# Rotary attention in twelve interleaved steps a group, with the outputs in quarters

### Which function is being tuned?

```python
qkv = x @ W_qkv
q, k, v = jnp.split(qkv, 3, axis=-1)
q, k, v = (reshape(q), reshape(k), reshape(v))      # b, heads, t, 8
q = _apply_rope(q, cos, sin)
k = _apply_rope(k, cos, sin)
att = jnp.einsum('bhqd,bhkd->bhqk', q, k) * scale
att = jnp.where(causal[None, None], att, -jnp.inf)
att = jax.nn.softmax(att, axis=-1)
out = jnp.einsum('bhqk,bhkd->bhqd', att, v)
out = out.transpose(0, 2, 1, 3).reshape(b, t, c)
return out @ W_proj
```

### What was edited?

The list becomes twelve steps a turn. A step has one pack, then none to two score units (a unit is one head and one query tile, sixteen a group), and in given steps one of the other tasks. The outputs come in four quarters, one for each key tile, in steps 5 to 8. The row maxima follow the units one by one, so four of them stand ahead of the addition of the maxima instead of two. Keys come in step 4, queries in step 7, the ending of the last sequence in steps 2 and 11. VectorE copies the queries in both versions. The matmuls and elementwise operations themselves are the same.

```diff
-UNITS, PACKS, PT_COLS = 8, 12, 5120
+UNITS, PACKS, PT_COLS = 16, 12, 5120
...
+            units_at = (2, 2, 1, 2, 1, 1, 2, 1, 1, 2, 1, 0)
             for n in range(-2, last + 1):
                 b, g = divmod(n, NG)
-                for i in range(4):
-                    first = (n - 1, 9) if i == 0 else (n, 3 * i - 3)
-                    packs = [(first[0], first[1] + k) for k in range(3)] if 0 <= first[0] < last else []
-                    for pack in packs[0:2]:
-                        yield "pack", pack
...
+                ending = 1 <= b < B and g > 0
+                u = 0
+                for step in range(PACKS):
+                    at = PACKS * n + step - 3
+                    if 0 <= at < PACKS * last:
+                        yield "pack", divmod(at, PACKS)
+                        if at % 4 == 3:
+                            yield "cut", (at // PACKS, at % PACKS // 4)
                     if 0 <= n + 1 < last:
-                        yield "scores", (n + 1, i, 0)
...
+                        for _ in range(units_at[step]):
+                            yield "unit", (n + 1, u)
+                            u += 1
+                    if step == 1 and 0 <= n < last:
                         yield "maxima", (n,)
...
-                    if i in (1, 2) and 0 <= n - 1 < last:
-                        yield "outputs", (n - 1, i - 1)
-                    if i == 1 and 0 <= n + 2 < last:
-                        yield "keys", (n + 2,)
-                    if i == 2 and 0 <= n + 2 < last:
-                        yield "queries", (n + 2,)
...
+                    if step == 4 and 0 <= n + 2 < last:
+                        yield "keys", (n + 2,)
+                    if step in (5, 6, 7, 8) and 0 <= n - 1 < last:
+                        yield "outputs", (n - 1, step - 5)
+                    if step == 7 and 0 <= n + 2 < last:
+                        yield "queries", (n + 2,)
...
-                def scores(n, i, p):
...
+                def unit(n, u):
+
+                    j, qt = u % 4, 3 - u // 4
+                    if u == 0:
                         pe.wait_ge(s_kd, n + 1)
                         pe.wait_ge(s_qd, n + 1)
...
+                    if UNITS * n + u >= 4:
+                        pe.wait_ge(s_m, UNITS * n + u - 3)
+                    rows = slice(32 * j, 32 * j + 32)
+                    mm(psum[j][:, 0:P * (qt + 1)], qaug[rows, n % 2, P * qt:P * qt + P],
+                       kaug[rows, n % 3, 0:P * (qt + 1)], start=True, stop=True, skip_group_check=True).then_inc(s_s, 1)
...
-                def outputs(n, half):
+                def outputs(n, kt):
...
-                    pe.wait_ge(s_cut, 4 * n + (1, 4)[half])
-                    for kt in ((0,), (1, 2, 3))[half]:
-                        for j in range(4):
...
+                    pe.wait_ge(s_cut, 4 * n + (1, 2, 4, 4)[kt])
+                    for j in range(4):
+                        o = (512 * j, 2048 + 512 * j, 4096 + 256 * j, 2048 + 512 * j + 384)[kt]
+                        ins = mm(psum[6][32 * j:32 * j + 32, P * kt:T], vaug[:, kt, 4 * g + j, :],
+                                 pT[:, n % 2, o:o + T - P * kt], start=(kt == 0), stop=(kt == TB - 1))
```

More of the change, by code:

```diff
@@ L331, in rope_order @@
                     projects.setdefault(early(NG * (b - 1) - 3 + i), []).append((b, i))
+            units_at = (2, 2, 1, 2, 1, 1, 2, 1, 1, 2, 1, 0)
             for n in range(-2, last + 1):
                 b, g = divmod(n, NG)
-                for i in range(4):
-                    first = (n - 1, 9) if i == 0 else (n, 3 * i - 3)
-                    packs = [(first[0], first[1] + k) for k in range(3)] if 0 <= first[0] < last else []
-                    for pack in packs[0:2]:
-                        yield "pack", pack
-                    if 0 <= n + 1 < last:
-                        yield "scores", (n + 1, i, 0)
[L341 to L346, removed]
-                        yield "maxima", (n,)
[L348 to L351, removed]
-                    if i in (1, 2) and 0 <= n - 1 < last:
-                        yield "outputs", (n - 1, i - 1)
-                    if i == 1 and 0 <= n + 2 < last:
-                        yield "keys", (n + 2,)
-                    if i == 2 and 0 <= n + 2 < last:
-                        yield "queries", (n + 2,)
-                    if i == 0:
+                ending = 1 <= b < B and g > 0
[6 more added lines that the diff above has]
+                            yield "cut", (at // PACKS, at % PACKS // 4)
+                    if 0 <= n + 1 < last:
+                        for _ in range(units_at[step]):
+                            yield "unit", (n + 1, u)
+                            u += 1
+                    if step == 1 and 0 <= n < last:
+                        yield "maxima", (n,)
+                    if step == 2:
                         for which in projects.get(n - 1, []):
@@ L361, in rope_order @@
                                 yield "project_high", which
-                    if i == 0 and 1 <= b < B and g > 0:
-                        yield "end", (b - 1, 2 * g - 2)
-                    if i == 3:
+                        if ending:
+                            yield "end", (b - 1, 2 * g - 2)
+                    if step == 3 and g == 0 and 2 <= b < B:
+                        yield "stats", (b - 2,)
+                    if step == 4 and 0 <= n + 2 < last:
[4 more added lines that the diff above has]
+                        yield "queries", (n + 2,)
+                    if step == 10:
                         for which in projects.get(n, []):
@@ L368, in rope_order @@
                             yield "values", (b,)
[L369 to L372, removed]
+                    if step == 11 and ending:
+                        yield "end", (b - 1, 2 * g - 1)
             yield "stats", (B - 2,)
@@ L631, in pack @@
                     ins.then_inc(s_st, 1)
-                def scores(n, i, p):
-                    u, qt = UNITS * n + 2 * i + p, 3 - i
-                    if i == 0 and p == 0:
+                def unit(n, u):
+                    j, qt = u % 4, 3 - u // 4
+                    if u == 0:
                         pe.wait_ge(s_kd, n + 1)
                         pe.wait_ge(s_qd, n + 1)
[L639 to L644, removed]
+                    if UNITS * n + u >= 4:
[3 more added lines that the diff above has]
+                       kaug[rows, n % 3, 0:P * (qt + 1)], start=True, stop=True, skip_group_check=True).then_inc(s_s, 1)
                 def maxima(n):
-                    pe.wait_ge(s_m, 2 * UNITS * (n + 1))
+                    pe.wait_ge(s_m, UNITS * (n + 1))
                     take(7, s_q2, n + 1)
@@ L652, in maxima @@
                     ins.then_inc(s_mt, 1)
-                def outputs(n, half):
+                def outputs(n, kt):
                     b, g = divmod(n, NG)
-                    if half == 0:
+                    if kt == 0:
                         pe.wait_ge(s_vd, b + 1)
                         take(6, s_o, n + 1)
-                    pe.wait_ge(s_cut, 4 * n + (1, 4)[half])
-                    for kt in ((0,), (1, 2, 3))[half]:
-                        for j in range(4):
[L664 to L667, removed]
+                    pe.wait_ge(s_cut, 4 * n + (1, 2, 4, 4)[kt])
[3 more added lines that the diff above has]
+                                 pT[:, n % 2, o:o + T - P * kt], start=(kt == 0), stop=(kt == TB - 1))
+                    if kt == TB - 1:
                         ins.then_inc(s_pv, 1)
@@ L677, in end @@
                             bank = i
-                            pe.wait_ge(s_m, 2 * UNITS * NG * B)
+                            pe.wait_ge(s_m, UNITS * NG * B)
                         else:
@@ L699, in rope_attention @@
                 units = dict(
-                    project=project, values=project_values, pack=pack, scores=scores, maxima=maxima,
+                    project=project, values=project_values, pack=pack, unit=unit, maxima=maxima,
                     outputs=outputs, end=end, keys=lambda n: spread(n, 2, s_kps, s_kd),
@@ L897, in pack, with outputs @@
                     A(pT[:, n % 2, at:at + w], psum[4 + m % 2][:, 0:w], ACT.Exp, scale=SCALE).then_inc(s_p, 1)
-                def outputs(n, half):
-                    if half == 1:
+                def outputs(n, kt):
+                    if kt == TB - 1:
                         act.wait_ge(s_pv, n + 1)
@@ L1161, in project, with queries, unit @@
                     tt(rope[:, i], psum[bank][:], cc["sin"] if i % 2 else cc["cos"], ALU.mult).then_inc(s_qkr, 1)
[L1163 to L1177, removed]
+                def queries(n):
+                    dve.wait_ge(s_qps, n + 1)
+                    V.tensor_copy(qaug[:, n % 2], psum[7][:]).then_inc(s_qd, 1)
+                def unit(n_, u):
+                    k, j, qt = UNITS * n_ + u, u % 4, 3 - u // 4
+                    w, at = P * (qt + 1), 32 * j + MAX_ROW
```

(7 more changed lines are left out.)

### What does the profiler show before the change?

How to read it: one execution, slowest core, us unless ns; L and a number is a source line. 1 busy time by engine, 2 the same in 40 slices (tenths; PEclk the granted TensorE clock), 3 DMA queues, 4 the chain that set the end, 5 groups by cost and what they waited for, 6 DMA issues and landing times.

```text
span 1424.0 us, 17710 instructions
## 1 busy us (share of the span) xinstructions
PE 1208.4 (85%) x5537; PEld 885.0 (62%) x5537; DVE 1049.4 (74%) x2461; ACT 669.6 (47%) x1237; POOL 104.7 (7%) x113
## 2 busy tenths in 40 slices
PE   4999995888889887999985589999687736799997
PEld 4888873334444446888873478888543725588886
DVE  6788875655565526888878778888866886788887
ACT  3777761244444434777740156666200100466663
POOL 1000002222221111000001000000100020100000
PEclk9999997566686657999997769999998877699999
DMA  3312101000000001222200022221000000122111
GB/s 119 120 60 76 71 1 59 1 1 1 1 1 1 1 1 48 88 74 59 75 15 1 0 76 66 82 74 60 0 0 0 1 1 0 40 95 74 59 60 29
DMA packets 32838, 56.65 MB, mean 40 GB/s; under 512 B 2340, under 2 KB 24264, under 8 KB 28552
## 3 DMA queue, kind: packets, MB, share of 16 engines
q1 hardware_dynamic: 32648, 55.61, 11.6%
q0 software_dynamic: 128, 0.26, 0.1%
HBM read 54.56 MB, written 1.31 MB: 39 GB/s over the span
## 4 chain that ended last, share of the span: by engine, by line
PE 78%; DVE 14%; ACT 5%; issue 1%; SPq 1%; DMA 0%; POOL 0%; ACTq 0%; DVEq 0%
PE psum_all L543 8%; PE psum_all L545 8%; PE psum_all L544 8%; PE psum_all L530 8%; PE psum_all L531 8%; PE psum_all L532 8%; PE psum_all L629 5%; PE psum_all L665 5%; PE psum_all L754 3%; ACT big L897 2%; DVE small L987 2%; PE psum_all L514 2%; PE psum_all L600 2%; PE psum_all L732 2%; PE psum_all L764 2%; PE psum_all L617 2%
## 5 line engine op out<-in xcount | busy, mean ns | idle before, releaser
L1096 DVE TENSOR_TENSOR bigr<-big,bigr 128x512 fp32r<-128x512 f32 x384 | 241.8, 685 | 0.0
L870 ACT ACTIVATE big<-psum_all,b1T 128x512 f32<-128x512 f32 x256 | 179.5, 701 | 85.0 <-PE psum_all L532 84.8
L872 ACT ACTIVATE big<-psum_all 128x512 f32<-128x512 f32 x256 | 159.6, 623 | 119.4 <-PE psum_all L532 119.2
L543 PE MATMUL psum_all<-bigr,w2h 128*128 128x512 f32 x512 | 202.3, 395 | 8.4 <-DVE bigr L1099 8.4
L530 PE MATMUL psum_all<-xTh,w1h 128*128 128x512 f32 x512 | 207.6, 405 | 0.0
L531 PE MATMUL psum_all<-xTl,w1h 128*128 128x512 f32 x512 | 205.8, 402 | 0.0
L532 PE MATMUL psum_all<-xTh,w1l 128*128 128x512 f32 x512 | 205.7, 402 | 0.0
L545 PE MATMUL psum_all<-bigr,w2l 128*128 128x512 f32 x512 | 200.1, 391 | 0.0
L544 PE MATMUL psum_all<-bigr,w2h 128*128 128x512 f32 x512 | 200.0, 391 | 0.0
L1176 DVE CUSTOM_DVE_ANT_0 masked<-psum_all,mask_row 128x512 bf16<-128x512 f32 (+3 forms) x256 | 114.0, 487 | 58.1 <-PE psum_all L643 57.7
L1094 DVE CAST bigr<-big 128x512 fp32r<-128x512 f32 x128 | 54.7, 428 | 114.0 <-ACT big L870 58.0
(11 more groups left out here) (202 smaller groups left out, 1706.2 us busy)
## 6 DMA issues: line engine op xcount, KB each, us to landing
big<-gates SPq DMA_DIRECT2D x32, 1024.0 KB, 4.7
w<-in_L_ffn_W_dram SPq DMA_DIRECT2D x32, 256.0 KB, 3.0
w<-in_L_ffn_moe_w_dram SPq DMA_DIRECT2D x32, 256.0 KB, 3.0
x<-in_L_attn_x_dram SPq DMA_DIRECT2D x2, 512.0 KB, 4.8
big<-in_const_dram SPq DMA_DIRECT2D x1, 1024.0 KB, 5.0
out_dram<-x SPq DMA_DIRECT2D x4, 256.0 KB, 2.3
constants<-in_const_dram SPq DMA_DIRECT2D x1, 904.5 KB
gates<-gT POOLq DMA_DIRECT2D x4, 64.0 KB, 1.9
```

Source lines behind the costliest of these rows:

```text
L543: mm(y, w2h[:, u, h], hh[:, v, h], start=(h == 0), stop=False)
L870: act_of = lambda dst: A(dst, psum[h][:], ACT.Relu, bias=bias)
L872: act_of = lambda dst: A(dst, psum[h][:], ACT.Gelu)
L1096: tt(hl[:, v, h], hid[:, v, h], hh[:, v, h].bitcast(F32), ALU.subtract).then_inc(s_hpart, 1)
```

### How fast was the old version?

| what | us |
|---|---|
| median of 3 runs | 1431.08 (1428.06 to 1432.62) |
| the profiled execution's own time | 1425.76 |
| its span | 1424.0 |
| TensorE busy in the span | 1208.4 |
| VectorE busy | 1049.4 |
| ScalarE busy | 669.6 |
| GpSimd busy | 104.7 |

### What did the forecast say?

The prediction took TensorE to bound the rotary stage: 1.2 us less idle time a turn at an unchanged clock, over some 16 turns, saves 19 us and gives 1411 us, with a range of 1378 to 1450.

### Did it help?

The edit cost 0.52% of the run time.

The changed kernel takes 1437.49 us (median of 20 runs, 1431.41 to 1447.48) against 1429.76 us (20 runs, 1426.38 to 1434.91): 7.7 us more, a ratio of 1.0052 with a 95% interval of 1.0038 to 1.0066. It got slower by half a per cent. The profiled execution took 1433.61 us, its span is 1431.9 us, and the mean granted clock of TensorE fell from 0.863 to 0.855.

A forecast was written before the change was run, and what follows sets the result against it.

The forecast's parts named there:

- The idle time: Rotary stage, TensorE: 1.2 us of the 2.1 us idle per turn goes, 19 us over some 16 turns.
- packs wait less for their banks: Rotary stage: with score units and output quarters between packs, exponentials finish before their bank is wanted; TensorE had stood 28.7 us.
- The unchanged mean clock: Rotary stage: TensorE's mean granted clock was counted on to stay at its average of 0.70.
- the way out: Rotary stage: quartered outputs raise the clock less often; at 0.58 a turn takes 18.9 us, kernel near 1461; slower overall 0.27.
- A denser TensorE would keep the clock: Rotary stage: busy TensorE may hold full clock longer; at 0.80 a turn takes 14.1 us, kernel about 1385 us.
- ScalarE's waits would shrink: Rotary stage: ScalarE's 77.2 us of waits for packs shrink, but beside a busy TensorE they pay nothing of their own.

### Why was the prediction wrong?

The forecast was 1411 us, in a range of 1378 to 1450, with faster as the likeliest outcome. The time lies in the range, but the kernel got 7.7 us slower.

**The main cause.** In the rotary stage the change filled TensorE's gaps and lost the clock by as much. Over 230 us of the stage TensorE's idle time fell from 30.6 to 14.6 us, its mean granted clock from 0.68 to 0.63, and the work done was the same to about 2% (135.6 and 135.7 us by the product of busy time and clock, 1083 and 1064 records of matmuls). The clock was lost because the outputs were cut into quarters. With the outputs put back into two blocks and all else of the change kept, the clock was 0.73 and the kernel took 1406.0 us, 24.9 us less than the kernel before, measured beside it at 1430.8 us (interval 13 to 28 us). With the quarters alone put into the kernel before, it took 1439.8 us in the median, and the clock over the 230 us was 0.63 in its profiled execution, one of the shorter ones. So the quarters cost 9.0 us in the old order (interval 4 to 13 us) and about 31.5 us in the new one (1437.5 less 1406.0, measured at different times), and the twelve steps with the outputs in blocks win 24.9 us. The win of the steps is a higher clock as well as less idle time: 105.6 of the 230 us at full clock against 81.9, and 24.9 us idle against 30.6.

**The idle time: right.** The prediction counted on 1.2 us less idle time in a turn of 17 us. Measured were 16.0 us less in 230 us, which is 1.2 us in 17. A little of that came with the lower clock: before, TensorE was idle 19.2 of 81.9 us at full clock and 11.5 of 148.1 us at half; after, 9.0 of 61.2 us and 5.6 of 168.8 us. With the shares of after and the clock levels of before, an estimate gives 13.7 us less. That packs wait less for their banks was right as well: TensorE stood 5.9 us for ScalarE's exponentials, after 28.7.

**The unchanged mean clock: the step that failed.** The prediction let the clock stay and turned the idle time straight into 19 us of gain. It had named the way out, that the dense output block raises the clock and quarters raise it less often, and had priced it at a clock of 0.58. That quarters lower the clock is what happened; it fell to 0.63 only, and so the kernel ended near even in place of 30 us slower. The trace before the change held the hint: the clock was 0.50 as the block of 24 output records began at 438.12 us and 1.00 from 441.60 us on, and of its twelve rises between 270 and 500 us eleven came within 1.2 us of the end of such a block. The prediction took that as an unknown, and gave slower a chance of about one in four, where the pattern recurred from turn to turn. That the time still lies in the stated range owes to its width: the gain and the loss nearly cancelled, which the prediction did not foresee.

**A denser TensorE would keep the clock: wrong.** The better case of the prediction had a busier TensorE holding a higher clock. The changed kernel stayed at 0.50 for 81.5 us in one piece, with TensorE busy 78.59 us of it, with turns of 18.18 us in it against about 17.0 before. The Trainium skill, in "TensorE: Matmul & The Clock Gate" (part 1, "What's actually happening"), says that the throttled clock is the default and that activity releases it. This case agrees in part: the clock rose within 1.2 us of the end of an output block eleven times in the kernel before, but TensorE busy for 96% of 81.5 us left it at half, so the busy share of the profile does not tell when it rises. The Trainium skill, in "Trainium Kernel Development and Optimization" (Performance Expectations), says that matmul busy time is a bad metric of how near a kernel is to its limit, and gives the pipelining of matmuls as the reason. This stage agrees that it misleads, with 8% more busy time (215.41 against 199.36 us) and no more work done, but here the lower clock is what goes with it.

**ScalarE's waits would shrink: wrong,** though nothing hung on it: they grew from 77.2 to 141.3 us. The slower TensorE is only part of that: with the outputs back in blocks, at a clock of 0.73, they were still 94.0 us.

**What stays open.** The first two layers alone differ by 3.0 us and the first three by 3.5 us, in runs that do not overlap. The other 4 us of the 7.7 are not located by any run; the last three layers by themselves were not tried. In the two whole-kernel traces, which differ by 7.9 us, the rotary stage ends 1.9 us later (539.53 and 541.41 us), the third layer takes 3.0 us more (its first addition stands at 740.31 and 745.19 us), and the three layers behind it 3.0 us more again, up to the spans' ends at 1424.0 and 1431.9 us. Part of the loss thus showed up in layers that nobody changed, in this one pair.

Nor was it settled what raises the clock. In the kernel before, the rises follow the block of 24 output records; in the changed order with blocks put back only four of eleven do, and six come up to 1.7 us ahead of the block. That the placing of the outputs decides the clock is shown; that the unbroken block itself is what raises it is not.

### What carries over to other kernels?

Where TensorE runs part of the time at half clock, multiply its busy time by the granted clock before and after, best in stretches of one clock level, and count the matmuls done beside it: a filled gap is worth something only if the progress per microsecond grows. Look for what the engine did just before each rise of the clock, and when the order of the work is made finer, try it with that piece kept whole. Two parts of one change can have opposite signs: here the finer steps were worth 24.9 us and the quartered outputs cost 31.5 us, and only the four combinations told.

### What did the runs show of the hardware?

- A busy TensorE is not a fast one: 81.5 us at a granted clock of 0.50 with 78.59 us busy.
- The order of the same matmuls moved the clock: over the same 230 us its mean was 0.68 with the outputs in blocks and 0.63 in quarters in the old order, and 0.73 and 0.63 in the new one. In the kernel before, eleven of twelve rises came within 1.2 us of the end of a block of 24 output records; with blocks put back into the changed kernel, four of eleven came within a block or just behind it.
- The time scatters with the clock: the quarters in the old order gave 1430.1 to 1447.5 us at mean clocks of 0.857 to 0.840, and the kernel before, beside them, 1426.3 to 1435.4 us at 0.863 to 0.857. Four runs with the blocks put back into the changed kernel gave 1403.6 to 1417.9 us at 0.876 to 0.866. The longer runs are by and large those with the lower clock.
- A layer that nobody touched took 200.8 and 203.8 us in the traces of the two whole kernels, and 206.2 us in both of the kernels cut off behind it. A single pair of traces does not locate a difference of half a per cent.
